# A graph convolution in split float32 on one core: six narrow and five wide steps, five projected chunks up front, and turnings inside a panel

**Profile.** How to read it: one execution, slowest core, us unless ns; L and a number is a source line. 1 busy time by engine, 2 the same in 40 slices (tenths; PEclk the granted TensorE clock), 3 DMA queues, 4 the chain that set the end, 5 groups by cost and what they waited for, 6 DMA issues and landing times.

```text
span 446.2 us, 4943 instructions
## 1 busy us (share of the span) xinstructions
PE 402.6 (90%) x1760; PEld 331.7 (74%) x1760; DVE 279.8 (63%) x279; ACT 281.2 (63%) x245; POOL 138.8 (31%) x303
## 2 busy tenths in 40 slices
PE   2998899999798839999699988999799999999995
PEld 2876688888587638888588866888578888877784
DVE  6354868685764764546663564646645567769974
ACT  2898686778777843878249681596715975355443
POOL 4377050503311350135301271021800424134450
PEclk9999899999999969999899996999979999999999
DMA  8999999999999994499927999089990999676543
GB/s 321 399 412 378 391 387 381 402 358 387 425 423 420 419 420 173 187 426 422 420 100 277 425 422 419 11 335 421 423 374 2 380 425 413 245 281 183 201 181 142
DMA packets 22472, 147.39 MB, mean 330 GB/s; under 512 B 2608, under 2 KB 2864, under 8 KB 6064
## 3 DMA queue, kind: packets, MB, share of 16 engines
q1 hardware_dynamic: 22448, 147.07, 81.5%
HBM read 142.87 MB, written 4.19 MB: 330 GB/s over the span
## 4 chain that ended last, share of the span: by engine, by line
PE 64%; DMA 10%; DVE 8%; ACT 6%; issue 6%; POOL 5%; SPq 0%; DVEq 0%; POOLq 0%; ACTq 0%
PE moved L654 14%; PE moved L655 14%; PE moved L656 14%; DMA at<-in_adj_t 5%; PE held L656 5%; PE held L654 5%; PE held L655 5%; DMA nat<-in_adj 5%; ACT nat L307 3%; PE moved L624 3%; PE moved L609 2%; DVE lo L512 2%; DVE stats L473 2%; DVE acc L527 1%; ACT hi L320 1%
## 5 line engine op out<-in xcount | busy, mean ns | idle before, releaser
L654 PE MATMUL moved<-hi,G 128*128 128x512 f32 x384 | 154.8, 403 | 11.7 <-DVE acc L527 7.1
L655 PE MATMUL moved<-lo,G 128*128 128x512 f32 x384 | 152.4, 397 | 0.0
L656 PE MATMUL moved<-hi,G 128*128 128x512 f32 x384 | 152.2, 396 | 0.0
L315 ACT CAST hi<-at 128x2048 fp32r<-128x2048 f32 x48 | 91.7, 1910 | 74.4 <-PE moved L656 62.5
L512 DVE TENSOR_TENSOR lo<-at,hi 128x2048 fp32r<-128x2048 f32 x48 | 109.9, 2291 | 44.6 <-ACT hi L315 44.5
L307 ACT ACTIVATE nat<-nat 128x2048 f32<-128x2048 f32 x64 | 122.3, 1914 | 20.3 <-DMA nat<-in_adj 20.1
L527 DVE TENSOR_TENSOR acc<-moved,acc 128x1024 f32<-128x1024 f32 x54 | 65.8, 1222 | 66.7 <-PE moved L656 66.6
L654 PEld LDWEIGHTS moved<-hi,G 128*128 128x128 f32 x384 | 74.3, 194 | 30.3 <-DVE acc L527 9.3
L656 PEld LDWEIGHTS moved<-hi,G 128*128 128x128 f32 x384 | 73.9, 192 | 15.8
L655 PEld LDWEIGHTS moved<-lo,G 128*128 128x128 f32 x384 | 73.9, 193 | 15.2
L424 POOL TENSOR_TENSOR row_sum<-part 128x1 f32<-128x1 f32 x32 | 7.7, 240 | 200.8 <-ACT nat L307 200.7
(11 more groups left out here) (50 smaller groups left out, 275.8 us busy)
## 6 DMA issues: line engine op xcount, KB each, us to landing
nat<-in_adj SPq DMA_DIRECT2D x64, 1024.0 KB, 11.9
at<-in_adj_t SPq DMA_DIRECT2D x64, 1024.0 KB, 10.8
nat<-in_x_t SPq DMA_DIRECT2D x6, 512.0 KB, 3.6
out<-nat SPq DMA_DIRECT2D x5, 512.0 KB, 2.6
at<-in_x SPq DMA_DIRECT2D x4, 512.0 KB, 5.0
turned<-in_x SPq DMA_DIRECT2D x4, 512.0 KB, 8.5
turned<-in_x_t SPq DMA_DIRECT2D x2, 512.0 KB, 4.5
out<-turned SPq DMA_DIRECT2D x2, 512.0 KB, 2.9
```

Of the source, the lines that this page charges most:

```text
L315: nc.scalar.copy(hi[g % RING][:, :, :], at[g % LA][:, :, :]).then_inc(hi_ready, 1)
L654: nc.tensor.matmul(into[:, f, :], big, hi[g % RING][:, t, :], start=begins, stop=False)
L655: nc.tensor.matmul(into[:, f, :], big, lo[g % RING][:, t, :], start=False, stop=False)
L656: mm = nc.tensor.matmul(into[:, f, :], small, hi[g % RING][:, t, :], start=False, stop=ends)
```

**Timings so far.**

- time, median of 3: 448.06 us (446.04 to 470.11)
- the profiled execution: 448.08 us, its span 446.2 us, mean granted clock 0.969
- TensorE (PE) busy: 402.6 us, 90%
- VectorE (DVE) busy: 279.8 us, 63%
- ScalarE (ACT) busy: 281.2 us, 63%
- GpSimd (POOL) busy: 138.8 us, 31%
- DMA: 147.39 MB, mean 330 GB/s

**Computes.**

```python
def _L0_gnn_ref(x, adj, W, b):
    rowsum = adj.sum(axis=1)
    d_inv_sqrt = jnp.where(rowsum > 0, rowsum ** (-0.5), 0.0)
    normalized_adj = d_inv_sqrt[:, None] * adj * d_inv_sqrt[None, :]
    support = normalized_adj @ x
    out = support @ W + b
    return jax.nn.relu(out)
h = jnp.maximum(_layernorm(x, axis=-1), 0.0)
x = x + _L0_gnn_ref(h, adj, L0_gnn_W, L0_gnn_b)
```

**Change tried.** Chunk 4 joins those projected ahead of step 0 (loaded into a part of acc), and a third chunk is used unscaled. The steps become six narrow and five wide. The three chunks that remain are done in steps 6 to 8, turned in the middle of the panel at position 5 and projected in the middle of that at position 6; the turnings of the degree rows in the last step also move to the middle of a panel. The PSUM pair of such work is the one that the running panel does not use. In the first step the panel in held[0] waits for the copy of chunk 4's product. On VectorE the subtraction of a slot comes ahead of G in a wide step, the scaled G is made two slots after its row sums, and the loads and the sums of rows are spread otherwise. (Blank lines are left out.)

```diff
@@ -20,7 +20,7 @@
 PW = 512
 BW = PW // P
 SLOT = 4
-WIDTHS = [2, 2, 2, 2, 4, 4, 4, 4, 4, 4]
+WIDTHS = [2, 2, 2, 2, 2, 2, 4, 4, 4, 4, 4]
 NP = 8
 NB = 32
 STEPS = len(WIDTHS)
@@ -28,10 +28,16 @@
 FIRST = [sum(WIDTHS[:k]) for k in range(STEPS)]
 NARROW = [w == 2 for w in WIDTHS]
-RAW = 2
-AHEAD = 4
+RAW = 3
+AHEAD = 5
 HELD = 2
+def chunk_of(k):
+    c = k - 1
+    return c if AHEAD <= c < NP else None
 def panel_order(k):
@@ -54,7 +60,7 @@
 def nat_table():
-    spread = {(2, 4): (2, 2, 0, 0), (2, 8): (3, 3, 2, 0), (4, 8): (2, 2, 1, 1, 1, 1, 0, 0)}
+    spread = {(2, 4): (2, 2, 0, 0), (2, 8): (2, 3, 3, 0), (4, 8): (1, 2, 1, 1, 1, 1, 1, 0)}
     table, m = [], 2 * WIDTHS[0]
     for k in range(LAST):
         for count in spread[WIDTHS[k], 2 * WIDTHS[k + 1]]:
@@ -64,6 +70,20 @@
 NATS = nat_table()
+def scale_slots():
+    table = {}
+    for g, (k, q, _) in enumerate(SLOTS):
+        for m in NATS[g]:
+            if m % 2 and m // 2 >= RAW * BW:
+                last = BASE[k + 1] - 1
+                table.setdefault(min(g + 2, last), []).append(m // 2)
+    return table
+MADE = scale_slots()
 def slot_done(g):
@@ -145,7 +165,9 @@
         def h(c):
-            if c < AHEAD:
+            if c == AHEAD - 1:
+                flat = acc[:, NP - HELD - 1, :, :].rearrange("p f r -> p (f r)")
+            elif c < AHEAD:
                 e = c % 2
                 flat = at[2 + c // 2][:, 2 * e:2 * e + 2, :].rearrange("p a k -> p (a k)")
             else:
@@ -214,29 +236,30 @@
         uses = {}
-        freed = []
-        def use(key, signal, count):
-            uses[key] = len(freed)
-            freed.append((signal, count))
+        over = [None] * ROT
+        def use(key, pair, signal, count):
+            uses[key] = (pair, over[pair])
+            over[pair] = (signal, count)
         for c in range(AHEAD):
-            use(("turn", c), hT_ready, c + 1)
+            use(("turn", c), c % ROT, hT_ready, c + 1)
         gathered = 0
         for k in range(STEPS):
             for pos, i in enumerate(panel_order(k)):
                 if i >= HELD:
+                    use(("panel", k, i), gathered % ROT, taken, gathered + 1)
                     gathered += 1
-                    use(("panel", k, i), taken, gathered)
-                if AHEAD <= k < NP and pos == 4:
-                    use(("turn", k), hT_ready, k + 1)
-                if AHEAD <= k < NP and pos == 6:
-                    use(("project", k), hW_ready, k - RAW + 1)
+                c = chunk_of(k)
+                if c is not None and pos == 5:
+                    use(("turn", c), gathered % ROT, hT_ready, c + 1)
+                if c is not None and pos == 6:
+                    use(("project", c), gathered % ROT, hW_ready, c - RAW + 1)
                 if k == LAST and pos % 2 == 0:
-                    use(("d_row", pos // 2), d_row_ready, pos // 2 + 1)
+                    use(("d_row", pos // 2), gathered % ROT, d_row_ready, pos // 2 + 1)
         def pair_of(key):
-            return moved[uses[key] % ROT]
+            return moved[uses[key][0]]
         def chunk_product(c):
             return held[c % 2] if c < AHEAD else pair_of(("project", c))
@@ -270,6 +293,8 @@
             load_x(3)
             for m in range(2 * WIDTHS[0]):
                 load_nat(m)
+                if m == 1:
+                    load_x(4)
             load_slot(0)
             load_slot(1)
             sp.dma_start(b_sb[:, :], b).then_inc(b_landed, DMA)
@@ -280,11 +305,14 @@
                     sp.wait_ge(G_ready, G_count(NB - 1))
                     for pos in range(LX):
                         sp.dma_start(x_out(pos), x_t[order[pos]]).then_inc(x_out_landed[pos], DMA)
-                if q == 2 and AHEAD <= k < NP:
-                    load_x(k)
+                if q == 2 and chunk_of(k) is not None:
+                    load_x(chunk_of(k))
+                if not NARROW[k]:
+                    if g + 2 < len(SLOTS):
+                        load_slot(g + 2)
                 for m in NATS[g]:
                     load_nat(m)
-                if g + 2 < len(SLOTS):
+                if NARROW[k]:
                     load_slot(g + 2)
             for pos in range(NP - 1):
                 sp.wait_ge(out_ready, pos + 1)
@@ -330,7 +358,7 @@
                 act.wait_ge(hW_done, c + 1)
                 nc.scalar.copy(G[:, BW * c:BW * (c + 1), 0, :],
-                               held[c][:, :, :].rearrange("p a (t f) -> p (a t) f", f=D)).then_inc(raw_hi_made, 1)
+                               held[c % 2][:, :, :].rearrange("p a (t f) -> p (a t) f", f=D)).then_inc(raw_hi_made, 1)
             def take_product(c):
                 act.wait_ge(hW_done, c + 1)
@@ -357,19 +385,26 @@
             round_raw(1)
             take_turned(3)
             sum_nat(3)
-            take_product(2)
+            round_raw(2)
+            take_turned(4)
             round_slot(0)
             take_product(3)
             round_slot(1)
+            take_product(4)
             for g, (k, q, _) in enumerate(SLOTS):
-                for m in NATS[g]:
-                    sum_nat(m)
+                c = chunk_of(k)
+                if NARROW[k]:
+                    for m in NATS[g]:
+                        sum_nat(m)
                 if g + 2 < len(SLOTS):
                     round_slot(g + 2)
-                if AHEAD <= k < NP and q == 5:
-                    take_turned(k)
-                if AHEAD <= k < NP and q == 7:
-                    take_product(k)
+                if c is not None and q == 5:
+                    take_turned(c)
+                if not NARROW[k]:
+                    for m in NATS[g]:
+                        sum_nat(m)
+                if c is not None and q == 6:
+                    take_product(c)
                 if k == LAST:
                     if q == 0:
                         act.wait_ge(b_landed, DMA)
@@ -450,18 +485,19 @@
             rstd_of(0)
             mean_of(2)
             mean_of(3)
+            mean_of(4)
             scale_of(0)
             rstd_of(1)
             scale_of(1)
-            rstd_of(2)
-            rstd_of(3)
             for k in range(LAST):
                 first = FIRST[k + 1]
                 for t in range(WIDTHS[k + 1]):
-                    if AHEAD <= k < NP and t == 2:
-                        mean_of(k)
-                        rstd_of(k)
+                    if t == 2 and chunk_of(k) is not None:
+                        mean_of(chunk_of(k))
+                        rstd_of(chunk_of(k))
                     scale_of(first + t)
+                if 2 <= k + 2 < AHEAD:
+                    rstd_of(k + 2)
             for pos in range(NP):
                 widen(pos)
@@ -483,7 +519,7 @@
                 dve.wait_ge(raw_hi_made, c + 1)
                 tiles = slice(BW * c, BW * (c + 1))
                 nc.vector.tensor_tensor(out=G[:, tiles, 1, :],
-                                        in0=held[c][:, :, :].rearrange("p a (t f) -> p (a t) f", f=D),
+                                        in0=held[c % 2][:, :, :].rearrange("p a (t f) -> p (a t) f", f=D),
                                         in1=G[:, tiles, 0, :].bitcast(F32), op=ALU.subtract).then_inc(raw_ready, 1)
             def make_G(j):
@@ -563,30 +599,36 @@
             take_stats(3)
             centre(2)
             centre(3)
+            take_stats(4)
             rest_of_raw(0)
+            centre(4)
             rest_of_raw(1)
+            rest_of_raw(2)
             for g in range(2):
                 for c in range(2):
                     subtract(g, c)
             for g, (k, q, panels) in enumerate(SLOTS):
-                n = len(panels)
-                for m in NATS[g - 1] if g else ():
-                    if m % 2 and m // 2 >= RAW * BW:
-                        make_G(m // 2)
-                if AHEAD <= k < NP and q == 3:
-                    take_stats(k)
-                if n == 1 and g + 2 < len(SLOTS):
+                c = chunk_of(k)
+                if NARROW[k] and NARROW[SLOTS[g + 2][0]]:
+                    for p in range(2):
+                        gather(k, 2 * q + p)
+                        subtract(g + 2, p)
+                elif NARROW[k]:
+                    for p in range(2):
+                        gather(k, 2 * q + p)
                     subtract(g + 2)
-                if AHEAD <= k < NP and q == 4:
-                    centre(k)
+                elif g + 2 < len(SLOTS):
+                    subtract(g + 2)
+                if c is not None and q == 3:
+                    take_stats(c)
+                if c is not None and q == 4:
+                    centre(c)
+                for j in MADE.get(g, ()):
+                    make_G(j)
                 if k == LAST and q >= 1:
                     add_x(q - 1)
-                for p in range(n):
-                    gather(k, q * n + p)
-                    if n == 2 and NARROW[SLOTS[g + 2][0]]:
-                        subtract(g + 2, p)
```

(28 more changed lines are left out.)

**Effect.** Run time went down by 6.5%.

The changed kernel takes 417.66 us (median of 4, 415.75 to 419.11) against 447.05 us before; the ratio is 0.9349 with a 95% interval of 0.9288 to 0.941. (The ratio leaves out one run of the kernel before, of 470.11 us, in which the chip was in its slower state; the medians do not.) The run that was profiled took 419.11 us and has a span of 417.3 us, 28.9 us less than before.

A forecast was written before the change was run, and what follows sets the result against it. The prediction took TensorE as the bound, with its waits to be won: 448 - 27 (turnings and clock) - 3 (gathers) - 3 (chunk 4) + 4 (loads) + 2 (projections' pairs) = 421 us, lowered to 419, range 410 to 432.

The forecast's parts named there:

- the main term: At the four turnings: nearly all of 27 us go, TensorE's 18.2 us of waits for the centred chunk plus the clock loss.
- 9 us for the clock after them: After each wait at the four turnings: matmuls and transposes at the lowered clock cost 2 to 2.5 us, 9 in all.
- The step that missed: Wide steps: three turnings a slot and a half (8 us) later, centring ahead of G, so nearly all 27 us go.
- The gathers: Turnings inside a panel give the gather time to finish: 3 of 7.1 us of waits for it won.
- Chunk 4 up front and the start: Chunk 4's 4.4 us of work moves to the front; first panel some 4 us later, extra load 1.3 us; 3 won.
- The loads: Entry from narrow to wide steps and two more narrow steps: little room on the DMA, 4 us of added waits.
- The 2 us allowed for the pairs of the projections: At the projections' pairs: new waits, 2 us added.

**Why the prediction was right, and where its reasons were not.**

**The main cause.** Before, VectorE stood still in each wide step that prepared a chunk: G (the projection scaled for the multiplication) of the next step's third tile waited for a row scale that GpSimd computed only after that chunk's mean and rstd, and a subtraction, the centring and a gather stood behind that G in VectorE's program order. TensorE reached the turning meanwhile, waited 18.2 us in four places, and ran on at the low clock after each. VectorE's waits for the row scale in the kernel before (us in total, times, longest us):

```profile
DVE G L494 <- POOL s L432: 15.1, 8, 3.8
```

Four of these eight, of 3.84, 3.53, 3.44 and 3.66 us, stand right ahead of the four turnings: 14.5 us, beside the 18.2 us that TensorE waited there. The chain at the first of them (start us, us, what):

```profile
150.17 1.32 DVE stats L473 x4
...
155.88 1.04 POOL rstd L418
...
158.68 0.20 POOL s L432
158.97 0.36 DVE G L494
```

The centring and TensorE's turning could only follow. The change takes the third tile's G out of that slot, by loading its last rows one slot later and by making G two slots after its row sums instead of one. With that spread of the loads and G's timing put back alone the kernel took 428.5 us instead of 417.7; with GpSimd's rstd then moved behind the third tile's scale it took 416.3 us; with the timing put back but the new spread kept it took 418.9 us. So with the turning at its later place it is that one dependence, and not the distance as such.

How the gain divides: with the turnings put back to the end of a panel and VectorE's part put back too (its order, G's timing, the loads' spread) the kernel took 439.5 us; with VectorE's part as changed and only the place put back 422.4 us, so VectorE's part alone brings 17.1 us; with the place as changed and VectorE's part put back 432.8 us, so the place alone brings 6.7 us. Which piece of VectorE's part counts at the old place was not run apart.

**What bounds the kernel, and the size of the main term: held.** The prediction took TensorE as the bound and counted 18.2 us of waits at the turnings and 9 us for the clock after them as won. After the change no turning in a wide step waits. Idle time fell by 20.2 us and the busy time of the same matmuls by 8.7 us, and the stretch from 180 to 330 us is full.

**The step that missed: what closes the wait.** The prediction gave it to the turning's later place, "a slot and a half (8 us)", and to the centring ahead of G. The place is only half a slot later, from the end of one panel to the middle of the next: 12 matmuls, 2.7 us, less than any of the four waits (3.5 to 7.3 us). With VectorE's order put back alone (G ahead of the subtraction and the centring) the kernel took 415.1 us, ratio to the kernel before 0.9291 (0.9211 to 0.937): the order brings nothing once the third tile's G is in another slot, for then no G waits for GpSimd. (Where G does wait, putting back the order as well took 432.8 us instead of 428.5, and these intervals overlap a little.) With the place put back alone it took 422.4 us, 4.7 us more (the intervals overlap a little), with no wait for the centred chunk and short waits for gathers. With the whole of VectorE's part put back and the later place kept, it took 432.8 us: TensorE waited 12.5 us at the three turnings, 9.0 us of it because the centring itself was still 1.7 to 4.1 us late, the rest for the gather of the panel before, which stood behind the centring on the same VectorE. My expectation for that run (420 us) made the same mistakes as the prediction: it took the place to be worth 8 us, and it looked at one result of VectorE and not at what stood behind it in program order.

**The gathers: the size was near, the reason held only in part.** The prediction counted 3 of 7.1 us of waits for a gather as won, from turnings in the middle of a panel. These waits fell to 3.1 us (2.4 + 0.7), by 4.0 us. But none of the six had stood at the turning of a chunk: two ended at 115.8 and 119.7 us (3.3 us), one at 150.2 us (1.6 us), and three stood behind the turnings of the degree rows in the last step (2.2 us), where one of 2.4 us is left. What took away most of the first three (0.7 us of such a wait is left there) was not isolated. That a turning in the middle of a panel spares waits is true in the changed kernel: with turnings and projections back at the end of a panel, four waits of 3.2 us in all came up.

**Chunk 4 up front and the start: about right.** The prediction counted 3 us. The first panel started at 33.5 us instead of 28.6, and the wait of 3.4 us for the first gather was gone. With the steps and chunk 4 put back alone the kernel took 421.4 us, 3.7 us more than with them (ratios 0.9434 and 0.9349, whose intervals overlap a little).

**The loads: one place worse, the rest better.** The prediction allowed 4 us for waits on loads at the entry to the wide steps and in two narrow steps. From 60 to 125 us TensorE never waited, at a DMA share of 0.93 to 1.00. At the entry it waited 6.5 us for G in two pieces, and 8 matmuls took 0.43 to 0.68 us instead of 0.23 (1.9 us more), so 8.4 us in that one place. The steps were not to blame: with four narrow steps that wait was 5.8 us. Only the first of the two waits (3.0 us, to 168.34) hangs on a load: a slot of at landed at 163.16 us, ScalarE rounded it to 165.10, and VectorE subtracted before it made G. In the second (3.5 us, to 173.50) the last row scale had been ready since 164.77 us, but VectorE made the next G at 172.58, behind two gathers (2.35 us) and a subtraction (2.28 us), as the changed order of the last narrow step has it. No run put that order back, so what it costs is not shown. The 2 us allowed for the pairs of the projections did not come.

The misses nearly cancel: about 4 us more were lost at the entry and 1.1 us at the start; 2 us more were won at the projections, 1 us at the gathers, and 2.0 us of waits for lo (1.1 + 0.9) went that the prediction had left out. That the sum came out near is thus partly luck. The large term was read from the waits and its size held, but the prediction would have come out the same had the spread of the loads, which it did not count, been left as it was; that kernel, with G's timing of before too, took 428.5 us.

**What to carry to other kernels.**

When an engine waits for a result of an in-order engine, follow the chain back to the first instruction there that itself waits, and move that one (17.1 us here, with the order behind it); moving the consumer later brought 6.7 us, and the next result behind the first then had to be waited for as well. Count how far a move goes in instructions: here it was 12 matmuls and not 36. A helper engine's order matters as much as its load: GpSimd was busy 31% of the span, and seven small instructions of an rstd ahead of one row scale cost 12 us. A stall of TensorE can be dearer than its length: in the kernel before, after the waits of 3.5 to 7.3 us, 2 to 9 matmuls took 0.43 us instead of 0.23, and after three of the four waits the eight transposes took 1.94 us instead of 0.87.

**What the runs showed of the hardware.**

A small GpSimd instruction took ten times its usual time when it started while VectorE subtracted hi from a slot of at (two operands in SBUF). Two rows of the timeline of the changed kernel, GpSimd's and VectorE's (start us, us, instruction):

```profile
197.81 0.19 POOL L450 TENSOR_SCALAR m_eps<-m 128x4 f32<-128x4 f32 x1
198.09 2.14 POOL L451 TENSOR_SCALAR mean_dif<-mean_dif 128x4 f32<-128x4 f32 x1
```

```profile
197.85 2.29 DVE L548 TENSOR_TENSOR lo<-at,hi 128x2048 fp32r<-128x2048 f32 x1
200.07 1.13 DVE L515 TENSOR_SCALAR turned<-turned,minus_mean 128x256 f32<-128x256 f32 x4
```

The 128 x 4 instruction ended at 200.23 us, 0.09 us after the subtraction (200.14 us). The changed kernel has six such cases beside subtractions of a whole slot (three of 128 x 4, three of 128 x 1), all of 2.14 to 2.26 us, and all end 0.05 to 0.09 us after the subtraction. In the kernel before it was the chunk's mean that was caught (2.25 us from 151.85, with the subtraction from 151.70 to 153.99), so part of the slow chain on GpSimd was made by VectorE itself. The Trainium skill, page "SBUF — State Buffer", section "Who interferes with whom", says that a VectorE instruction with two SBUF inputs contends with a GpSimd instruction that reads SBUF. The traces here agree: the GpSimd instruction was held until VectorE's ended.
